# Four graph layers on one core: x.W1 between the steps of the source sort, two of five one-hot products on VectorE, and one register load for eight blocks

### Which function is being tuned?

```python
edge_index = jnp.stack([src, dst])
# layer 0
agg = jax.ops.segment_sum(x[src], dst, num_segments=N_NODES)
h = (1.0 + eps) * x + agg
h = jax.nn.relu(h @ W1 + b1)
out = h @ W2 + b2
# layers 1 and 2 sum over the same edges (layer 2 with edge_weight);
# layer 3 gathers h[src], multiplies by a filter of the edge, and sums by dst
x = _layernorm(x + _L0_gnn_ref(x, edge_index, L0_gnn_W1, L0_gnn_b1, L0_gnn_W2, L0_gnn_b2), axis=-1)
...
```

### What does the change do?

- The transposes of x and x.W1 move from behind the ten steps of the source sort into them: each step of the sort is followed by one column of the permute, one tile's transposes, one column, the product x.W1 of the tile before, and two columns. Transposes use bank 2 and products bank 3, where both used both.
- From the 68th column of the permute on (LATE = 67), VectorE writes two of the five products itself, straight from the place and the value, and ScalarE the other three.
- VectorE prepares the base mask of a source step one step ahead, and makes four columns' one-hots in a step instead of two.
- One of the two memsets that followed the last column, with its copies of the diagonal, goes in front of the one-hots of the last 16 columns.
- In the loop over the blocks the places of eight blocks are loaded to registers at once, in the first half of an iteration; before, four in each half.

```diff
+LATE = EJ // STEP - PERM_FROM + 2 * PERM_LAG
+LAST = 16
...
             def x_transposed(t):
-                b, r = bank[2 + t % 2], rows_of(t)
+                b, r = bank[2], rows_of(t)
                 if t == 0:
                     pe.wait_ge(x_in, 33)
-                if t >= 2:
-                    pe.wait_ge(done["l0_xT"], t - 1)
+                if t >= 1:
+                    pe.wait_ge(done["l0_xT"], t)
...
             def x_up(t):
-                b, r = bank[2 + t % 2], rows_of(t)
+                b, r = bank[3], rows_of(t)
                 if t == 0:
                     pe.wait_ge(w_in[0], 16)
-                    pe.wait_ge(done["l0_xT"], NT)
-                if t >= 2:
-                    pe.wait_ge(done["l0_up"], t - 1)
+                pe.wait_ge(done["l0_xT"], t + 1)
+                if t >= 1:
+                    pe.wait_ge(done["l0_up"], t)
...
+            pe.wait_ge(offs_out, 1)
             pe.wait_ge(ind_ready[SRC], 1)
-            for t in range(BLOCKS_J):
+            for t in range(NT):
                 src_places(t)
+                permute(1)
+                x_transposed(t)
+                permute(1)
+                if t:
+                    x_up(t - 1)
                 permute(2)
             chunk_places(SRC)
-            pe.wait_ge(offs_out, 1)
-            for t in range(NT):
-                x_transposed(t)
-                permute(2)
-            for t in range(NT):
-                x_up(t)
-                permute(3)
+            x_up(NT - 1)
             permute(len(PERM_COLS))
...
-                    for k in range(FIELDS):
+                    for k in range(2 if q >= LATE else 0, FIELDS):
                         last = A(scaled[0:EP, r, k, :], oh_lo[0:EP, r, :], ACT.Copy, scale=by[k])
...
-            scale(2 + 2 * BLOCKS_J)
-            for t in range(NT):
-                r = rows_of(t)
-                act.wait_ge(full, first["l0_xT"] + t + 1)
-                A(xT0[:, :, t * P:t * P + r], bank[2 + t % 2].rearrange("p (k n) -> p k n", k=KT)[:, :, 0:r], ACT.Copy).then_inc(done["l0_xT"], 1)
+            scale(3)
+            for t in range(NT + 1):
+                if t < NT:
+                    r = rows_of(t)
+                    act.wait_ge(full, first["l0_xT"] + 2 * t + (t == 0))
+                    A(xT0[:, :, t * P:t * P + r], bank[2].rearrange("p (k n) -> p k n", k=KT)[:, :, 0:r], ACT.Copy).then_inc(done["l0_xT"], 1)
+                    scale(2)
+                if t:
+                    r = rows_of(t - 1)
+                    act.wait_ge(full, first["l0_xT"] + 2 * t + (t < NT))
+                    A(xa[0:r, t - 1, :], bank[3][0:r, :], ACT.Copy).then_inc(done["l0_up"], 1)
                 scale(2)
-            for t in range(NT):
-                act.wait_ge(full, first["l0_up"] + t + 1)
-                A(xa[0:rows_of(t), t, :], bank[2 + t % 2][0:rows_of(t), :], ACT.Copy).then_inc(done["l0_up"], 1)
-                scale(3)
             scale(len(PERM_COLS))
...
                     v.tensor_scalar(oh_lo[0:EP, r, :], iotab[0:EP, :], pos_lo[:, j:j + 1], None, ALU.is_equal).then_inc(lo_made, 1)
+                    if q >= LATE:
+                        for k in range(2):
+                            v.tensor_scalar(scaled[0:EP, r, k, :], iotab[0:EP, :], pos_lo[:, j:j + 1], pair_rec[:, j, k:k + 1], ALU.is_equal, ALU.mult)
                     v.tensor_scalar(oh_hi[0:EP, r, :], chunk_iota[0:EP, :], pos_hi[:, j:j + 1], None, ALU.is_equal).then_inc(hi_made, 1)
...
+            def spread_bases(t):
                 if t >= 2:
                     dve.wait_ge(pos_done[SRC], t - 1)
                 v.tensor_tensor(base_mask[:, t % 2, :, :], base_parts[0:2 * LJ, t * NT:(t + 1) * NT].unsqueeze(1).to_broadcast([2 * LJ, LJ, NT]),
                                 ident2[:, :].unsqueeze(2).to_broadcast([2 * LJ, LJ, NT]), ALU.mult).then_inc(mask_made, 1)
+
+            spread_bases(0)
+            for t in range(BLOCKS_J):
+                if t + 1 < BLOCKS_J:
+                    spread_bases(t + 1)
                 places(SRC, t, LJ)
                 split_places(SRC, t, True)
-                one_hots(2)
+                one_hots(4)
...
             link(v.memset(adj_t[:, CLEAR_FROM:CLEAR_TO], 0.0))
             loops_in(NT // 2, NT)
-            one_hots(len(PERM_COLS))
-
+            one_hots(len(PERM_COLS) - LAST - split_to[0])
             dve.wait_ge(full, first["l0_up"] + NT)
-            dve.wait_ge(perm_step, len(PERM_COLS))
             link(v.memset(adj_t[:, 0:CLEAR_FROM], 0.0))
             loops_in(0, NT // 2)
+            one_hots(LAST)
+            dve.wait_ge(perm_step, len(PERM_COLS))
             v.memset(adj_t[:, CLEAR_TO:2 * AW_COLS], 0.0).then_inc(adj_zero, 1)
...
-
-                    _, places = nc.values_load_multi_w_load_instructions(
-                        pair_offs[0:1, ds(before, AB)], engines=[mybir.EngineType.DVE], min_val=0, max_val=AW_COLS - P,
-                        skip_runtime_bounds_check_because="a sum of some of the steps between blocks; all of them make the last block's place")
+                    if h == 0:
+                        _, block_at[:] = nc.values_load_multi_w_load_instructions(
+                            pair_offs[0:1, ds(before, 2 * AB)], engines=[mybir.EngineType.DVE], min_val=0, max_val=AW_COLS - P,
+                            skip_runtime_bounds_check_because="a sum of some of the steps between blocks; all of them make the last block's place")
...
-                        a = adj[:, :, ds(places[k], P)]
+                        a = adj[:, :, ds(block_at[h * AB + k], P)]
```

More of the change, by code:

```diff
@@ L1320, in select @@
                 v.tensor_scalar(sel_b[:, c, 1, :], iotab[:, :], dense[:, ds(col + 1, 1)], None, ALU.is_equal).then_inc(sel_ready, 1)
+            block_at = []
             def half(i, h, first=False, last=False):
```

### Where does the old version spend its time?

One profiled execution on the slowest core, in us unless ns is written; L12 is line 12 of the kernel. 1 busy time (PEld: TensorE's weight loads), 2 busy tenths in 40 slices (PEclk: granted clock), 3 DMA queues, 4 the chain that ended last, 5 costly groups with the idle time before them and its releaser, 6 DMA issues.

```text
span 2399.7 us, 39923 instructions
## 1 busy us (share of the span) xinstructions
PE 2170.3 (90%) x8194; PEld 1250.7 (52%) x8194; DVE 1648.2 (69%) x4611; ACT 1262.7 (53%) x3671; POOL 1284.6 (54%) x1637
## 2 busy tenths in 40 slices
PE   3896595788879999999999799999999999999997
PEld 3453242666765545455444555555555555555555
DVE  8998524999996060101413688888888888888885
ACT  0496776777773010000110576666766767666664
POOL 1578576666666566640000566666666666666650
PEclk9698898555567999999999899999999999999999
DMA  5200211111112111110000333333333333333331
GB/s 191 70 3 3 87 22 16 15 15 15 14 15 61 33 37 15 15 50 0 22 19 1 103 100 98 97 102 94 100 99 96 102 96 99 98 98 102 95 97 43
DMA packets 72826, 146.45 MB, mean 61 GB/s; under 512 B 23565, under 2 KB 36098, under 8 KB 72391
## 3 DMA queue, kind: packets, MB, share of 16 engines
q0 software_dynamic: 46080, 103.42, 17.6%
q1 hardware_dynamic: 23740, 36.99, 4.6%
q10 hardware_dynamic: 2946, 5.28, 0.6%
HBM read 122.80 MB, written 22.30 MB: 60 GB/s over the span
## 4 chain that ended last, share of the span: by engine, by line
PE 74%; DVE 16%; issue 4%; ACT 3%; DVEq 1%; DMA 1%; POOL 0%; ACTq 0%; SPq 0%; POOLq 0%
PE ps L838 26%; PE ps L587 11%; PE ps L606 7%; PE ps L824 4%; PE ps L779 4%; PE ps L826 3%; PE ps L827 3%; PE ps L825 3%; PE ps L737 3%; PE ps L679 2%; ACT dense L955 2%; DVE dense L1320 2%; DVE adj_t L1342 2%; DVE dense L1319 2%; DVE adj_t L1157 2%
## 5 line engine op out<-in xcount | busy, mean ns | idle before, releaser
L838 PE MATMUL ps<-adj_t 128*128 128x512 f32 x1408 | 671.4, 599 | 0.1
L482 POOL DMA_INDIRECT src_table<-st_rec,st_idx x320 | 386.8, 1209 | 272.7 <-DMA st_rec<-records 177.7
L1044 ACT ACTIVATE adj_t<-adj_t 128x128 f32<-128x128 f32 x1056 | 344.6, 389 | 218.3 <-DVE adj_t L1496 217.1
L529 POOL DMA_INDIRECT adj_t<-z_table,adj_t x352 | 339.1, 963 | 168.2 <-DVE adj_t L1506 79.8
L838 PEld LDWEIGHTS ps<-adj_t 128*128 128x128 f32 x1408 | 253.6, 189 | 257.0 <-issue 215.0
L470 POOL DMA_INDIRECT pair_table<-dense x160 | 196.8, 1230 | 127.7 <-issue 126.6
L737 PE MATMUL ps<-dense 128*128 128x128 f32 x832 | 254.9, 444 | 0.0
L824 PE MATMUL ps<-dense_r 128*128 128x512 f32 x352 | 217.8, 619 | 2.3 <-POOL dense_r L537 2.3
L737 PEld LDWEIGHTS ps<-dense 128*128 128x128 f32 x832 | 208.9, 308 | 16.8
L606 PE MATMUL ps<-wring,dense 128*128 128x512 f32 (+1 forms) x480 | 208.6, 597 | 4.6 <-issue 3.2
L537 POOL TENSOR_TENSOR dense_r<-adj_t,dense_r 128x512 fp32r<-128x512 f32 x88 | 113.6, 1291 | 170.1 <-ACT dense_r L1053 170.0
(11 more groups left out here) (247 smaller groups left out, 3799.6 us busy)
## 6 DMA issues: line engine op xcount, KB each, us to landing
src_table<-dense SPq DMA_DIRECT2D x8, 704.0 KB, 7.0
adj_t<-src_table SPq DMA_DIRECT2D x88, 64.0 KB, 1.8
adj_t<-z_table,adj_t POOLq DMA_INDIRECT x352, 3.4
src_table<-st_rec,st_idx POOLq DMA_INDIRECT x320, 2.6
records<-dense SPq DMA_DIRECT2D x1, 5000.0 KB
st_rec<-records POOLq DMA_DIRECT2D x80, 62.5 KB, 2.2
wring<-in_edge_attr SPq DMA_DIRECT2D x2, 1562.5 KB
wring<-in_l_w SPq DMA_DIRECT2D x3, 1024.0 KB, 7.6
```

Of the source, the lines that this page charges most:

```text
L482: g.indirect_dma_start(out=src_table, out_offset=bass.IndirectOffsetOnAxis(ap=st_idx[0:EP, k, c:c + 1].bitcast(u32), axis=0), in_=st_rec[0 ...
L529: g.indirect_dma_start(out=zg[:, s, c, :], out_offset=None, in_=z_table, in_offset=bass.IndirectOffsetOnAxis(ap=dsti[:, s, c:c + 1].bitcas ...
L838: last = mm(bank[6 + h], oh[:, c, :], msg[:, c, h * D:(h + 1) * D], start=c == 0, stop=c == GROUP - 1)
L1044: last = A(msg[:, c, (2 + k) * P:(3 + k) * P], msg[:, c, MSG:MSG + P], ACT.Copy, scale=side[:, s, c, C_Y - ATT + k:C_Y - ATT + k + 1])
```

### How fast was the old version?

| | |
|---|---|
| time, median of 3 | 2405.64 us (2403.09 to 2406.53) |
| the profiled execution, its own time | 2401.41 us |
| its span | 2399.7 us |
| granted TensorE clock, mean | 0.916 |
| busy TensorE, VectorE, ScalarE, GpSimd | 90%, 69%, 53%, 54% of the span |

### What happened to the run time?

New time over old: 0.9849, so faster.

The changed kernel takes 2369.32 us (median) against 2405.8 us: 36.5 us less, a ratio of 0.9849 with a 95% interval of 0.983 to 0.9869. Of its four executions three took 2368.64 to 2369.56 us; one took 4683.14 us, which nothing here explains, and it is left out of the ratio. The prediction said 2360 us, 2344 to 2380.

The account below looks back on a forecast made before the run. No engine was taken as full before the block loop: TensorE waits for VectorE's chain in the sort, then columns go at ScalarE's pace. Savings of 37 + 7 + 4 = 48 us off 2405.6, some perhaps eaten, gave 2360 us, range 2344 to 2380.

Parts of the forecast that it names:

- the sum before the loop: Source sort to first block addition: columns end near 366 us rather than 403, 37 us, plus 7 us for the first memset.
- TensorE's own work: From the source sort to the last column: 85 us for 97 columns, 34 for x.W1, 12 for transposes and sort: 131 us.
- two pauses: TensorE's waits before the last column, not hidden, during VectorE's 8.0 us and 5.5 us memsets: about 10 us and 4 us.
- some handshakes: Before the last column: handshakes between engines, with VectorE's two more writes per column, add 10 us.
- The pause behind the memset that moved in front of the last 16 columns: Between the one-hots: the 5.5 us memset with its diagonal copies costs about 4 us.
- the first pause: VectorE's 8.0 us memset with small operations, some 16 us, against TensorE's ring of four columns (3.5 us): costs about 10 us.
- The load of eight places: Loop of blocks: one load of eight instead of two of four saves only a load's fixed part, counted as 4 us.
- The 21 us: Loop of blocks, kernel before: VectorE stands about 21 us in all for 104 register loads before the additions.
- The strongest way to the other side: Merged-loop rounds bound by handoffs at 13 us instead of 8.5, and a costlier load of eight: about 2415 us; slower 0.02.

### Why was the prediction right in direction and size, and where it missed?

The prediction was 2360 us, range 2344 to 2380, 0.95 for faster. Measured: 2369.32 us against 2405.8.

**Main cause.** TensorE hardly waits any more while it has the late columns of the permute (the matmuls that bring edge columns to their places) and x.W1 to do. From the source sort (the ten steps that place the records of layer 3) to the last column it stood idle for 47.0 us before and for 16.7 us after, for the same 626 matmuls; their own busy time fell by 8.3 us, for a reason that was not traced. One of the two memsets behind the last column went in front of the last 16 columns, and the time from the last column to the first addition of a block fell from 25.3 to 17.4 us. The loop over the blocks begins 42.9 us earlier in the profile. It takes both parts: with ScalarE writing all five products again the kernel took 2396.4 us (27 us more) and TensorE's idle time was 39.9 us; with x.W1 behind the sort again it took 2390.9 us (21.5 us more) and the idle time was 37.2 us. Between the steps x.W1 fills TensorE but leaves a tail of columns at ScalarE's 1.46 us; with the writes alone the sort's steps take 6.0 us, mostly for VectorE, and x.W1 comes on top behind them.

**Right: the sum before the loop.** The prediction added TensorE's own work (131 us for 97 columns, x.W1, transposes and the sort's matmuls), two pauses and some handshakes, put the last column at 366 us, and counted 44 us in all. The last column ended at 368 us, in an execution whose source sort began 3.4 us later than before, and the first addition came 42.9 us earlier. TensorE was busy for 137.7 us there.

**Mis-sized inside that sum, with errors that cancel.** The pause behind the memset that moved in front of the last 16 columns was put at 4 us and is 7.25 us; the first pause was put at 10 us and is 7.1 us. The 10 us for handshakes were too many, since outside the two pauses TensorE was idle for 2.3 us only; its own work was 137.7 us where the prediction had 131. That the total came out within 1 us is therefore partly luck. What the moved memset, the base mask a step ahead and the four one-hots in a step are worth by themselves was not tried.

**Wrong: the load of eight places.** The prediction said that one load of eight places instead of two of four saves what is fixed in a load, "I count 4 us". The loop became 9.2 us longer from first to last addition (317.5 to 326.7), and with two loads of four put back the changed kernel took 2358.8 us, 10.5 us less, 8.7 us of it in the loop. The term is thus off by 13.2 us, more than the distance from the 2360 us predicted to the 2369 us measured. Three things were missed:

- What is fixed in a load was saved on the queue and hardly on VectorE. Four places take 344 ns and eight take 599 ns, so 104 loads of four and 52 of eight take 35.8 and 31.1 us: 4.6 us less, about the 4 us of the prediction. But what delayed VectorE's additions went only from 37.1 to 35.8 us, 1.3 us less, and in the changed kernel with two loads of four it was 32.7 us, since loads of four hide in part and those of eight do not. The Trainium skill, "Runtime: NRT & Kernel Launch", section "Instruction fetch mechanics", puts a register load, of the kind that the runtime adds, at about 200 ns for each register. These traces agree that the time grows with the number of registers; in size they differ, 344 ns for four and 599 ns for eight, and the measurement decides.
- The pause of a load in the second half of the iteration covered TensorE's four blocks. Without it VectorE reaches its next half too early and waits: idle time ended by TensorE before the first one-hot went from 2.8 to 13.4 us. The prediction said that TensorE was nearly full in the loop and still put this wait at nothing. With TensorE's second product made cheaper that wait went, and the loop gained 8.9 us.
- The loads cost more than was read from the profile before. The 21 us were the idle time shown before the additions, which over the whole loop is 22.2 us in 72 pauses; from start to start the 104 loads delayed the additions by 37.1 us, and a changed kernel without any load had a loop 35.4 us shorter than with loads of four.

How much of the loss belongs to each can't be told to the microsecond. In the timelines, 3.1 us of the difference between one load of eight and two of four stand before the additions and 5.8 us before the next one-hots, where the waits for TensorE are. With the cheaper product, where those waits are gone, one load of eight was still 6.5 us slower than two of four, but there loads of four also hide better (29.5 us exposed instead of 32.7).

**The strongest way to the other side** was named as merged rounds of 13 us with a load of eight that costs more than two of four. The rounds took 7.92 us; the second half came true, for the loop if not for the load itself (599 ns against twice 344).

**What was not settled.** The source sort began 3.4 us later in the profiled execution after than before, and from 0.6 to 5.5 us later in the profiles of the variants (by the last write of the sort's indicators, 203.0 us before, 206.4 us after, 203.6 to 208.5 us in the variants). I did not trace this. Part of it is variation between executions: the changed kernel and the one with two loads of four are the same up to there and lie 2.7 us apart. The 1.9 us behind the loop were not traced either.

### What carries over to other kernels?

Where three engines hand work along in a ring, write down for each stage how long the fullest engine is idle and what it waits for; independent work (here x.W1) belongs into those waits, and the feeding engines must then be made as quick as the full one, or the gain stops half way (with one of the two undone, and the load of eight in place, 8.6 or 14 us of the 36.5 were left).

A batched load of registers is worth its fixed part at most: look up the duration of the load at both sizes before batching, and how much of the small loads is hidden already. And before taking a pause out of one half of a double-buffered loop, look at what the other engine does in that pause; if it needs the time, the pause comes back as a wait.

### What did the runs show of the hardware that I had not expected?

- A register load on VectorE's queue takes 344 ns for four values and 599 ns for eight, and little of it is hidden: 104 loads of four cost 35.4 us of the loop (318.0 us against 282.6 us without them).
- The granted clock of TensorE over the loop rose from 0.63 to 0.84 when the loads on VectorE were taken out, though TensorE's work per block was the same: its matmuls of the loop were busy for 194.8 us instead of 249.2 us. With the cheaper product and one load of eight they were busy for 106.0 of 318.0 us, and the granted clock was 0.50, so less work for TensorE did not bring the higher clock. An estimate of the time in a loop that keeps the clock of the present trace can be far off: with 1.2 GHz for the kernel without loads I foretold 310 to 318 us, and it took 282.6 us.
